# Square root on ScalarE and reciprocal on VectorE for the last two FFN tiles of a three-layer attention kernel

**Profile.** How to read it: one execution, slowest core, us unless ns; L and a number is a source line. 1 busy time by engine, 2 the same in 40 slices (tenths; PEclk the granted TensorE clock), 3 DMA queues, 4 the chain that set the end, 5 groups by cost and what they waited for, 6 DMA issues and landing times.

```text
span 114.6 us, 4992 instructions; the slowest of 8 cores (112.3 to 114.6 us)
## 1 busy us (share of the span) xinstructions
PE 108.6 (95%) x1800; PEld 90.9 (79%) x1800; DVE 98.7 (86%) x251; ACT 81.3 (71%) x242; POOL 80.8 (71%) x193
## 2 busy tenths in 40 slices
PE   6999999999999999999999999999999999999930
PEld 6869777888778987779877888777788789999930
DVE  5345698999899999999999999999999984979991
ACT  2317866777789888798787977777975867778700
POOL 5004444477889888889888898888988425898851
PEclk9999999999999999999999999999999999999996
DMA  2788312213214132010111111111111000000021
GB/s 62 171 203 265 122 28 81 78 32 92 47 28 111 32 78 64 20 26 19 28 24 24 25 29 19 25 26 18 26 25 32 19 0 6 0 26 23 23 69 46
DMA packets 10697, 5.94 MB, mean 52 GB/s; under 512 B 7081, under 2 KB 10034, under 8 KB 10674
## 3 DMA queue, kind: packets, MB, share of 16 engines
q1 hardware_dynamic: 10384, 5.43, 19.0%
q10 hardware_dynamic: 290, 0.21, 0.6%
HBM read 3.55 MB, written 0.52 MB: 36 GB/s over the span
## 4 chain that ended last, share of the span: by engine, by line
PE 80%; DVE 8%; POOL 4%; DMA 3%; issue 3%; POOLq 1%; DVEq 0%
PE pt_bank L502 20%; PE score_banks L490 14%; PE ot_bank L523 12%; PE proj_bank L472 5%; PE proj_bank L457 4%; PE tail_bank L537 4%; PE ot_bank L548 3%; DMA with_w_k<-first_k 3%; PE proj_bank L449 3%; PE tail_bank L557 3%; DVE f_scaled L982 2%; DVE f_stats L966 2%; PE proj_bank L591 2%; PE proj_bank L421 2%; PE proj_bank L476 1%
## 5 line engine op out<-in xcount | busy, mean ns | idle before, releaser
L902 DVE TENSOR_REDUCE row_max<-score_banks 128x16 f32<-128x1024 f32 x24 | 29.4, 1224 | 4.9 <-PE score_banks L490 4.4
L910 DVE TENSOR_TENSOR shifted<-score_banks,row_max 128x512 f32<-128x512 f32 x48 | 30.9, 686 | 0.8
L1117 POOL TENSOR_TENSOR Kx<-KT,own_head 128x256 f32<-128x256 f32 x34 | 20.7, 613 | 14.7 <-ACT KT L736 14.7
L776 ACT ACTIVATE PT<-pt_bank 128x512 f32<-128x512 f32 x48 | 29.2, 608 | 1.2 <-PE pt_bank L502 1.1
L502 PE MATMUL pt_bank<-ident,shifted 128*128 128x128 f32 x192 | 29.6, 277 | 0.0
L502 PEld LDWEIGHTS pt_bank<-ident,shifted 128*128 128x128 f32 x192 | 21.6, 141 | 1.3 <-DVE shifted L910 0.2
L787 ACT ACTIVATE OT<-ot_bank 128x256 f32<-128x256 f32 x24 | 9.2, 383 | 13.8 <-PE ot_bank L523 13.5
L523 PEld LDWEIGHTS ot_bank<-PT,Vx 128*18 128x18 f32 x768 | 12.0, 114 | 8.8 <-DMA Vx<-Vn 6.9
L490 PE MATMUL score_banks<-Kx,QT 32*64 32x256 f32 x384 | 17.0, 409 | 0.2
L523 PE MATMUL ot_bank<-PT,Vx 128*18 128x64 f32 x768 | 15.8, 223 | 0.0
L1127 POOL TENSOR_TENSOR a_rstd<-a_var_eps,neg_half 128x1 f32<-128x1 f32 x24 | 13.6, 567 | 2.0
(11 more groups left out here) (131 smaller groups left out, 225.7 us busy)
## 6 DMA issues: line engine op xcount, KB each, us to landing
Vx<-Vn SPq DMA_DIRECT2D x84, 18.0 KB, 1.8
wide_rows<-wide SPq DMA_DIRECT2D x1, 704.0 KB, 11.2
xcT<-turned SPq DMA_DIRECT2D x1, 512.0 KB, 9.8
state<-x SPq DMA_DIRECT2D x2, 256.0 KB, 6.5
w<-weights SPq DMA_DIRECT2D x2, 256.0 KB, 2.9
out<-state SPq DMA_DIRECT2D x8, 64.0 KB, 1.5
w_kqv<-weights SPq DMA_DIRECT2D x2, 192.0 KB, 2.7
xcT<-turned SPq DMA_DIRECT2D x1, 256.0 KB, 7.5
```

What stands on the lines that cost most here:

```text
L776: nc.scalar.activation(PT[:, g.par, h, :, :].rearrange("p c q -> p (c q)"), pt_bank[:, :], ACT.Exp, scale=SCALE).then_inc(pt_ready[h], 1)
L902: nc.vector.tensor_reduce(row_max[:, g.par, :, :].rearrange("p g (r h) -> p (g r) h", h=OWN), every, AX.X, ALU.max).then_inc(max_ready, 1)
L910: nc.vector.tensor_tensor(shifted[:, g.par, h, :, :].rearrange("p (r h) k -> p r h k", h=OWN), scores(h), top.to_broadcast([P, 2, OWN, S]) ...
L1117: last = nc.gpsimd.tensor_tensor(Kx[:, g.par, b, :, :], keys, own, ALU.mult)
```

**Old kernel.**

| what | value |
|---|---|
| time, median of 3 runs | 115.42 us (115.12 to 115.72) |
| the profiled execution's own time | 116.44 us |
| span of its slowest core (core 4) | 114.6 us (cores: 112.3 to 114.6) |
| TensorE busy | 108.6 us (95%) |
| VectorE busy | 98.7 us (86%) |
| ScalarE busy | 81.3 us (71%) |
| GpSimd busy | 80.8 us (71%) |

**Task.**

```
x = norm(x + attn0(q=x, kv=ctx, mask))  # layer 0: relu on q, k and v
x = norm(x + attn1(q=x, kv=x))          # layer 1: self attention
x = norm(x + attn2(q=x, kv=ctx))        # layer 2: cross attention
ff = relu(x @ ff_w1 + ff_b1) @ ff_w2 + ff_b2
x = norm(x + ff)

def _layernorm(x, g, b):
    mu = mean(x); var = mean((x - mu) ** 2)
    return (x - mu) * rsqrt(var + EPS) * g + b
```

**Patch.** For FFN tiles 6 and 7 GpSimd no longer makes the root. ScalarE takes the square root of variance plus EPS (`deviate`), behind its last ReLU, and VectorE the reciprocal (`f_invert`). The scale of tile 7 moves ahead of the finish of tile 6. A square root of a constant, whose result is not used, stands behind the second ReLU group on ScalarE. A constant column of EPS is set at the start.

```diff
+ROOT_ON_ACT = 6
...
+            def deviate(f):
+                act.wait_ge(fn.mean_ready, f + 1)
+                nc.scalar.activation(deviation[:, f:f + 1], fn.mean_var[:, f % SLOTS, 1:2], ACT.Sqrt, bias=eps_col[:, :])\
+                    .then_inc(deviation_ready, 1)
...
-            act.wait_ge(consts_set, 1)
+            act.wait_ge(consts_set, 2)
             nc.scalar.activation(table_loaded[:, :], neg_half[:, :], ACT.Exp)
...
             f_relu(1)
+            nc.scalar.activation(root_loaded[:, :], eps_col[:, :], ACT.Sqrt)
             copy_ot(Tile(G - 1))
             f_copy(3)
...
             f_relu(7)
+            for f in range(ROOT_ON_ACT, TILES):
+                deviate(f)
...
+            def f_invert(f):
+                dve.wait_ge(deviation_ready, f - ROOT_ON_ACT + 1)
+                nc.vector.reciprocal(fn.rstd[:, f % SLOTS:f % SLOTS + 1], deviation[:, f:f + 1]).then_inc(fn.rstd_ready, 1)
...
             mean(fn, 7)
+            f_scale(7)
+            f_invert(6)
             f_finish(6)
-            f_scale(7)
+            f_invert(7)
             f_finish(7)
...
             nc.gpsimd.memset(neg_half[:, :], -0.5).then_inc(consts_set, 1)
+            nc.gpsimd.memset(eps_col[:, :], EPS).then_inc(consts_set, 1)
...
-            for f in range(4, TILES):
+            for f in range(4, ROOT_ON_ACT):
                 root(fn, f)
```

More of the change, by code:

```diff
@@ L129, in build @@
         hidT = sb("hidT", [P, 2, FCH, P])
+        eps_col = sb("eps_col", [P, 1])
+        deviation = sb("deviation", [P, TILES])
+        root_loaded = sb("root_loaded", [P, 1])
         class Norm:
@@ L224, in build @@
         f_y_done = sem("f_y_done")
+        deviation_ready = sem("deviation_ready")
         stored = sem("stored")
@@ L1169, in _ @@
             nc.gpsimd.memset(lay_masks[:, :], 0.0).then_inc(lay_zeroed, 1)
-            pool.wait_ge(consts_set, 3)
+            pool.wait_ge(consts_set, 4)
             nc.gpsimd.affine_select(out=ident[:, :], in_=ident[:, :], compare_op=ALU.not_equal, fill=1.0,
```

**Forecast.** TensorE was taken to bound the kernel almost to the end, then a short serial end on VectorE. Adding 0.63 us for the load and subtracting 0.03 for the root gave 0.6 us slower: 116.05 us, range 115.5 to 116.45.

**Outcome.** The edit hardly moved the run time (+0.5%).

The changed kernel takes 115.93 us (median; 115.62 to 117.13, 22 runs) and the kernel before 115.29 us in the same comparison (114.86 to 116.35, 22 runs). The ratio is 1.005, with a 95% interval of 1.0027 to 1.0073: it is slower by about 0.64 us, and the interval leaves 0.3 to 0.85 us. The single cores say the same: over all their spans in these runs the median is 113.6 us with the change; it is 112.8 us for the kernel before in the runs that stood beside the experiments. Medians and ranges are over all runs, while the ratios leave out the few slow ones, in which some cores took longer at a lower granted clock.

What follows compares the result with a forecast made beforehand.

Steps and rivals of the forecast that it cites:

- How far ScalarE's copy is put off: Behind the second ReLU group: load and dummy delay ScalarE's copy of the last tile's attention output by about 0.85 us.
- How late TensorE gets: From its turn of that copy to its last matmuls, TensorE runs about 0.75 us late, with no idle stretch behind.
- What VectorE hides of it: At the end, VectorE's 0.41 us lag behind TensorE hides part, leaving 0.6 to 0.65 us at the last mean.
- the rival that I named: Chain of waits through VectorE and GpSimd absorbs most of TensorE's delay: 115.5 us; no own chance, "same" had 0.40.
- What the new root brings: Between last mean and last finish: 0.95 to 1.05 us instead of 1.01, gain at most 0.1 us, counted as 0.03.
- The sum: Whole kernel: 0.63 us for the load minus 0.03 us for the root, 0.6 us slower.
- the term for the load: Table load behind the second ReLU group, counted at the end of the last mean: 0.63 us lost in the sum.

**Why the prediction was right, and which of its terms were off.**

**The outcome and its main cause.** I forecast 0.6 us slower, 116.05 us (that is 0.63 us above the 115.42 us known then), from a table load that ScalarE cannot hide and TensorE cannot make up. Measured was 115.93 against 115.29 us, a ratio of 1.005 (1.0027 to 1.0073). The main cause is the table load of the dummy square root behind the second ReLU group. With the dummy alone, and all roots still on GpSimd, the kernel was slower by a ratio of 1.0075 (1.0049 to 1.0102); with a ReLU in its place, which loads nothing, it was 0.9995 (0.9956 to 1.0034); with the whole change but the dummy behind the last ReLU it was 0.9987 (0.9956 to 1.0018).

**How far ScalarE's copy is put off.** I took 1.28 us for the load and 0.20 us for the dummy from the start of the kernel, against 0.59 us in which ScalarE would have waited. That makes 0.89 us, and I put it at about 0.85 us. Measured from the second ReLU group the copy of the last tile's attention output came 0.84 us later: it starts 0.11 us behind the start of the dummy, before the dummy's 0.20 us are over. A load late in the kernel costs just what it costs at the start: the changed kernel has it from 95.22 to 96.50 us, with the ReLU group ended at 95.20 and the dummy begun at 96.52.

The Trainium skill, in "ScalarE: Activation LUTs", section "What ACT_TABLE_LOAD costs", gives about 1283 ns for the load and adds about 1380 ns of drain, some 2.66 us for each switch. The first figure agrees with the 1.28 us here. The second does not show up: only 0.02 us lie between the load and the instruction on either side of it, so the measured 1.30 us decides. By the page's sum, as an estimate, the copy would have come some 1.4 us later than it did.

No second load follows, though ReLUs, copies and biased copies run behind the square root; the ReLU groups take 1.14 us on both sides. By "Table sets: the hidden batching unit" of the same page of the Trainium skill, relu, copy and identity are in every set; the trace agrees, with one load between the second ReLU group and the end of the kernel.

**How late TensorE gets.** I expected TensorE's turn (transpose) of the copy 0.75 us late, and the last matmul too. The 0.75 us does not follow from my own terms: a copy that starts at 97.98 us and takes 0.38 us ends at 98.36 us, 0.63 us behind the old start of the turn at 97.73 us. The turn was in fact 0.62 us late: before, TensorE had reached it 0.26 us after the copy's end, and now it follows 0.05 us behind.

But the last matmul was 0.82 us late, because of a hand-over right behind the first that I had not looked at. The turn of the next attention tile also needs ScalarE's next copy, the FFN input of tile 3. There the kernel before had next to no room: the turn's weight load started 0.12 us behind that copy's end (97.94 against 97.82 us), and it does so in the changed kernel (97.46 against 97.34 us). So ScalarE's delay passes on almost whole, and the turn starts 0.44 us after the first one instead of 0.24 us. The profile puts the wait down to "issue"; that it is this copy is read from the kernel's waits and from the equal 0.12 us, and wasn't tried by itself.

**What VectorE hides of it.** This step failed. I saw VectorE start the last residual 0.41 us behind TensorE and cut the 0.75 us to 0.6 to 0.65 us for it. Nothing was hidden: the lag is 0.41 us in the changed kernel as well. This lag is no reserve but what the last two tiles make. VectorE takes tile 6 almost as soon as TensorE delivers it, starts tile 7 1.26 us later (108.65 to 109.91 us), and TensorE needs only 0.98 us for a tile, half of the 1.95 us of its last 16 matmuls. Such a lag moves along with TensorE. So the rival that I named, that VectorE and GpSimd absorb most of TensorE's delay and the kernel takes 115.5 us, did not come about.

**What the new root brings.** I gave it 0.03 us, at most 0.1 us, because VectorE must do the scale of tile 7, the reciprocal and finish of tile 6 and the reciprocal of tile 7 between the last mean and the last finish. The trace has 0.05 us. The way over ScalarE is in fact short: with the load behind the last ReLU and only tile 7's root moved, the last finish started 0.63 us behind the last mean instead of 1.01 us. So VectorE's steps for tile 6 in between, not ScalarE's square root, ate the gain. I had priced the square root at the dummy's 0.20 us; it takes 0.30 us, which that order hid.

**The sum.** The terms as measured in the trace are 0.82 us for the load and -0.05 us for the root, 0.77 us, where I had 0.63 and -0.03. The measured difference of the medians is 0.64 us with an interval of about 0.3 to 0.85 us, which holds both sums; the cores' spans, 113.6 against 112.8 us, speak for the larger one. From the second ReLU group to the end of the last finish the trace has 17.99 us against 17.23 us, 0.76 us more. That the measured 0.64 us lies so near the forecast 0.6 us is partly luck: the term for the load was 0.19 us too small, 0.07 us of it at TensorE and 0.12 us in what VectorE was to hide.

**What to carry to other kernels.**

- The table load took 1.28 us of ScalarE's queue wherever it stood. Put the dummy that triggers it where nobody waits for what ScalarE does next, not merely behind the last use of the old table. In front of copies that TensorE needed, a gap of 0.59 us took up only part of it, and TensorE paid the rest. Behind the last ReLU the gap was 1.06 us in the changed kernel, also too short for the load, but the late square root was wanted 0.92 us after its end, and no loss showed.
- When an engine is held up, follow every result that it hands over from there on. The first hand-over here had 0.26 us of room, the next one none that the trace shows, and the second set the loss.
- When a result is handed to a faster engine, look at what the consumer's queue holds ahead of the instruction that uses it. Here four steps of VectorE stood between the mean and the last finish, and leaving tile 6 as it was brought that last finish 0.33 us nearer to the mean than moving both.
- A consumer's lag behind the busiest engine is not by itself a reserve. Here VectorE's 0.41 us came from the last two tiles themselves, was the same in both kernels, and hid nothing.

**What the runs showed of the hardware that I had not expected.**

A square root of a 128x1 column took 0.28 to 0.30 us with EPS as a column for its bias, against 0.20 us for the dummy, which has none. The Trainium skill, in "ScalarE: Activation LUTs", section "What ACT_TABLE_LOAD costs", has about 93 ns for each column operand of an activation, and the traces agree with 0.08 to 0.10 us. On VectorE the reciprocal of a 128x1 column takes 0.16 us and the step that needs its result starts 0.19 us after its start (111.05 to 111.24 us), so 0.03 us passed between the two. GpSimd needed 0.57 us for the power of -0.5 of such a column.
